# fp4 feed-forward: the subtraction that ends the rounding runs on GpSimd

### What is the reference?

```python
def fp4_quant_dequant(x):
    xb = x.reshape(shape[:-1] + (shape[-1] // BLOCK, BLOCK))
    scale = jnp.max(jnp.abs(xb), axis=-1, keepdims=True) / 6.0
    scale = jnp.maximum(scale, jnp.float32(1e-12))
    xn = xb / scale
    idx = jnp.searchsorted(_MID, jnp.abs(xn))
    q = _GRID[idx] * jnp.sign(xn) * scale      # grid 0, .5, 1, 1.5, 2, 3, 4, 6
    return q.reshape(shape)

def _L0_ffn_ref(x, w_gate, w_up, w_down):
    gate = fp4_linear(x, w_gate)               # both operands through fp4_quant_dequant
    y = fp4_linear(x, w_up)
    h = jax.nn.silu(gate) * y
    return fp4_linear(h, w_down)
```

### What does the change do?

The last step of the rounding, the subtraction of the big number, leaves VectorE. GpSimd does it in front of its product with the scale, and waits for its own subtraction through a semaphore. Since the big numbers now live longer, x and the two pairs of h have a buffer each in place of one for all.

```diff
-        self.expo, self.big = sb("expo", [P, width], I32), sb("big", [P, width])
+        self.expo, self.bigs = sb("expo", [P, width], I32), bigs or [sb("big", [P, width])]
...
-    def rounded(self, src, kind):
-        for k in range(self.LAST):
-            ins = self.step(k, src, kind)
-        return ins
+    def lifted(self, src, kind):
+        for k in range(self.LAST - 2):
+            self.step(k, src, kind)
+        self.ch.settle()
+        return self.nc.vector.scalar_tensor_tensor(src, src, 1.0 - 2.0 ** -23, self.bigs[kind][0:src.shape[0], 0:src.shape[1]], ALU.mult, ALU.add)
...
+    bigs = [sb(n, [P, 2 * FFN]) for n in ("x_big", "h_big0", "h_big1")]
+    x_lowered, h_lowered = sem("x_lowered"), sem("h_lowered")
...
             def inputs(b):
                 pool.wait_ge(x_rounded, b + 1)
+                nc.gpsimd.tensor_tensor(xs[:], xs[:], bigs[0][:, 0:S], ALU.subtract).then_inc(x_lowered, 1)
+                pool.wait_ge(x_lowered, b + 1)
                 FourBits.scaled(nc.gpsimd, scales[0], xs[:], xq[:].rearrange("p t d -> p (t d)")).then_inc(xq_ready, 1)
 
             def hidden(b, pair):
                 n = pair[0] // 2
                 pool.wait_ge(h_rounded, b * 2 + n + 1)
+                nc.gpsimd.tensor_tensor(pair_of(h, pair), pair_of(h, pair), bigs[1 + n][:], ALU.subtract).then_inc(h_lowered, 1)
+                pool.wait_ge(h_lowered, b * 2 + n + 1)
                 FourBits.scaled(nc.gpsimd, scales[1 + n], pair_of(h, pair), pair_of(hq, pair)).then_inc(hq_ready, 1)
...
-                four.rounded(xs[:], 0).then_inc(x_rounded, 1)
+                four.lifted(xs[:], 0).then_inc(x_rounded, 1)
...
-                four.rounded(pair_of(h, pair), 1 + pair[0] // 2).then_inc(h_rounded, 1)
+                four.lifted(pair_of(h, pair), 1 + pair[0] // 2).then_inc(h_rounded, 1)
```

More of the change, by code:

```diff
@@ L439, with __init__ @@
     LAST = 8
-    def __init__(self, nc, sb, ch, width, scales):
+    def __init__(self, nc, sb, ch, width, scales, bigs=None):
         self.nc, self.ch, self.scales = nc, ch, scales
-        self.expo, self.big = sb("expo", [P, width], I32), sb("big", [P, width])
+        self.expo, self.bigs = sb("expo", [P, width], I32), bigs or [sb("big", [P, width])]
         self.amax, self.inv = (sb(n, [P, width // QB]) for n in ("amax", "inv"))
@@ L464, in step @@
         am, sc, iv = self.amax[0:p, 0:nb], self.scales[kind][0:p, 0:nb], self.inv[0:p, 0:nb]
-        ex, bg = self.expo[0:p, 0:n], self.big[0:p, 0:n]
+        ex, bg = self.expo[0:p, 0:n], self.bigs[kind][0:p, 0:n]
         if k:
@@ L1112, in _ @@
             step, settle = ch.step, ch.settle
-            four = FourBits(nc, sb, ch, 2 * FFN, scales)
+            four = FourBits(nc, sb, ch, 2 * FFN, scales, bigs)
             def inputs(b):
@@ L1147, in _ @@
             with v.Fori(0, B - 1) as b:
-                ch.enter(b, 1 + 3 * (four.LAST - 1))
+                ch.enter(b, 1 + 3 * (four.LAST - 2))
                 inputs(b + 1)
```

### What does the profiler show before the change?

One profiled execution on the slowest core, in us unless ns is written; L12 is line 12 of the kernel. 1 busy time (PEld: TensorE's weight loads), 2 busy tenths in 40 slices (PEclk: granted clock), 3 DMA queues, 4 the chain that ended last, 5 costly groups with the idle time before them and its releaser, 6 DMA issues. The chain is left out here.

```text
span 660.9 us, 8929 instructions
## 1 busy us (share of the span) xinstructions
PE 482.4 (73%) x2476; PEld 325.0 (49%) x2488; DVE 437.0 (66%) x1052; ACT 214.0 (32%) x448; POOL 145.1 (22%) x148
## 2 busy tenths in 40 slices
PE   3447798898989746787722489544699799999970
PEld 2131443443434324555511365214555699999970
DVE  5789596877859778888878547679533345444533
ACT  1211334243344211222100255372222155555530
POOL 3345100000000111112311000003077423344330
PEclk9965699999999957876755579756599989999995
DMA  6679000000000000000000000003992201111105
GB/s 195 68 176 204 17 2 3 1 1 2 0 12 2 0 1 0 0 0 0 1 0 0 0 0 1 1 0 79 189 359 69 56 22 44 47 45 41 46 19 190
DMA packets 39954, 31.33 MB, mean 47 GB/s; under 512 B 11676, under 2 KB 34535, under 8 KB 39797
## 3 DMA queue, kind: packets, MB, share of 16 engines
q1 hardware_dynamic: 37397, 26.70, 17.4%
q0 software_dynamic: 2528, 4.30, 2.1%
HBM read 20.86 MB, written 10.38 MB: 47 GB/s over the span
## 5 line engine op out<-in xcount | busy, mean ns | idle before, releaser
L802 ACT ACTIVATE attend_probs<-attend_ps_s 128x512 f32<-128x512 f32 x80 | 47.1, 595 | 69.9 <-PE attend_ps_s L666 57.5
L1939 DVE TENSOR_TENSOR experts_hT<-experts_sg,experts_ps_u 128x512 f32<-128x512 f32 x39 | 26.8, 687 | 61.7 <-ACT experts_sg L1822 61.7
L906 DVE SCALAR_TENSOR_TENSOR attend_probs<-attend_probs,attend_ps_l 128x512 f32<-128x512 f32 x70 | 47.8, 682 | 29.5 <-PE attend_ps_l L679 16.6
L689 PE MATMUL attend_ps_o<-attend_probs,attend_v_own 128*128 128x512 f32 x128 | 66.6, 601 | 0.8 <-DVE attend_probs L906 0.6
L1762 PE MATMUL experts_ps_g<-experts_xT,experts_c 128*128 128x128 f32 x312 | 62.0, 281 | 1.3 <-ACT experts_xT L1818 1.3
L1763 PE MATMUL experts_ps_u<-experts_xT,experts_c 128*128 128x128 f32 x312 | 61.8, 280 | 0.0
L1689 POOL DMA_INDIRECT outputs_by_rank<-experts_y_sb,experts_x_in x39 | 43.2, 1107 | 79.1 <-ACT experts_y_sb L1826 78.1
L861 DVE TENSOR_REDUCE attend_top<-attend_ps_p 128x2 f32<-128x308 f32 x112 | 50.5, 474 | 2.4 <-PE attend_ps_p L650 1.2
L1762 PEld LDWEIGHTS experts_ps_g<-experts_xT,experts_c 128*128 128x128 f32 x312 | 48.7, 197 | 1.9 <-ACT experts_xT L1818 1.9
L1763 PEld LDWEIGHTS experts_ps_u<-experts_xT,experts_c 128*128 128x128 f32 x312 | 48.7, 197 | 0.0
L1773 PE MATMUL experts_ps_y<-experts_c,experts_hT 128*128 128x128 f32 x312 | 43.3, 282 | 0.5 <-DVE experts_hT L1939 0.5
(11 more groups left out here) (362 smaller groups left out, 1008.6 us busy)
## 6 DMA issues: line engine op xcount, KB each, us to landing
experts_w<-in_L_ffn_w_e SPq DMA_DIRECT2D x2, 2048.0 KB, 21.6
att_qs<-q_pieces SPq DMA_DIRECT2D x24, 128.0 KB, 6.2
tokens_by_expert<-experts_blank SPq DMA_DIRECT2D x1, 2535.0 KB, 18.8
experts_x_in<-tokens_by_expert SPq DMA_DIRECT2D x39, 65.0 KB, 1.8
experts_w<-in_L_ffn_w_e SPq DMA_DIRECT2D x8, 256.0 KB, 6.9
experts_back<-outputs_by_rank SPq DMA_DIRECT2D x8, 256.0 KB, 4.1
q_pieces<-project_qp SPq DMA_DIRECT2D x4, 384.0 KB, 6.2
att_sel_f<-in_c_sel SPq DMA_DIRECT2D x1, 1280.0 KB, 5.4
```

The lines of the kernel that those rows point to most:

```text
L689: nc.tensor.matmul(ps_o[:, half, :], v, probs[:, c % W, :], start=(c % TH == 0), stop=(c % TH == TH - 1)).then_inc(probs_used, 1)
L802: nc.scalar.activation(probs[:, c % W, :], ps_s[:, c % 2, :], ACT.Exp).then_inc(probs_ready, 1)
L906: nc.vector.scalar_tensor_tensor(probs[:, c % W, :], probs[:, c % W, :], 1.0, floor_bank(c, following), ALU.min, ALU.max).then_inc(probs_c ...
L1939: nc.vector.tensor_tensor(hT[:, r % R, :], sg[:, r % R, :], ps_u[:, r % 2, :], ALU.mult).then_inc(h_ready, 1)
```

### What were the times without the change?

| what | value |
|---|---|
| time, median of 3 runs | 664.59 us (662.49 to 665.2) |
| span of the profiled execution | 660.9 us |
| DVE (VectorE) busy in the span | 437.0 us, 66% |
| PE (TensorE) busy in the span | 482.4 us, 73% |
| POOL (GpSimd) busy in the span | 145.1 us, 22% |
| from 282.0 to 302.5 us, about one turn of the loop | DVE 18.24, PE 15.93, ACT 4.61, POOL 3.83 us busy of 20.50 |

### What happened to the run time?

The edit hardly moved the run time (+0.43%).

| | before | after |
|---|---|---|
| time, median of 20 runs each | 663.38 us | 666.19 us |
| span of the profiled execution | 660.9 us | 664.2 us |
| DVE busy in the span | 437.0 us | 432.6 us |
| POOL busy in the span | 145.1 us | 163.4 us |

The ratio after to before is 1.0043, with a 95% interval of 1.0029 to 1.0057: slower by 2.8 us; the interval is clear of 1, and the change is under half a per cent. The forecast was 665.4 us, with a range of 663.0 to 668.6; it added 0.8 us to a kernel before taken at 664.59 us.

A forecast was written before the change was run, and what follows sets the result against it. The prediction took the stage as not bound by VectorE alone, which waits 1.43 us per batch for ScalarE behind the x chain. Two batches at +0.3 us, start -0.2, end +0.4 sum to +0.8: 665.4 us, range 663.0 to 668.6.

The forecast's parts named there:

- The step that VectorE waits for ScalarE at the second gated product: In each batch VectorE waits 1.43 us there for ScalarE; the x chain grows 0.5 us and saved VectorE time lengthens the wait.
- The cost on GpSimd: Estimated time of the moved subtractions on GpSimd, at 2.2 ns per element: 1.12 us for x, 1.55 us for a pair of h.
- The step that the copy of xs slips in between the two GpSimd instructions: After the first pair's narrowing: copy ends 1.9 us behind it, scale operation held until 3.4 us against 3.6 before; gain 0.2 us.
- The way to slower that was named: Copy waits for both GpSimd instructions: 1.4 us more in each of two batches, together 3.5 us, 668.9 us; slower by over 0.5%: 0.16.
- The start: Beginning of the stage: 0.5 - 0.9 + 0.2, a change of -0.2 us.
- The end: End of the stage: 0.5 - 0.9 - 0.9 + 1.7, a change of +0.4 us.

### Why was the prediction right, and where its sum was not?

**The cause of the measured 2.8 us.** It is, for the greater part, the subtraction on x. With the subtraction on x alone moved to GpSimd the kernel was 2.4 us slower (ratio 1.0036, 1.0012 to 1.0060). With the subtraction on h alone moved, twice as many instructions and each longer, nothing changed that two series could show (1.3 us and 0.0 us faster). x is at the head of the chain that ends VectorE's wait for its gated products. GpSimd needs 1.27 us for what VectorE did in 0.69, and the hand-over adds 0.08, so the chain is about 0.6 us longer in each of four batches. Part of this the relief on h gives back: with x alone moved the two turns of the loop, from one addition of an output to the next, were 0.67 and 0.33 us longer, with both moved 0.40 and 0.21 us. The rest of what VectorE saved stands in front of that same wait: over the stage the wait for ScalarE grew from 7.7 to 14.7 us. A second cost is VectorE being held while GpSimd works; it is told below.

**The step that VectorE waits for ScalarE at the second gated product, so that the relief does not come back: right.** VectorE had nearly a full turn of work, 18.2 us of 20.5, and still the relief was not a gain. But the wait is only 1.43 us deep. With the subtraction on no engine the kernel was 7.2 us faster (ratio 0.9891): the x chain shortened with it, and TensorE ran at a mean granted clock of 0.91 in a turn against 0.75. The relief is real where the chain in front of the wait shortens too; how much of the 7.2 us is the clock's is not shown.

**The cost on GpSimd, 1.12 us for x and 1.55 us for a pair of h: a little low.** They took 1.27 and 1.68 us. The estimate divided a 2048-element instruction by its length and left the fixed part out: 1684 - 1266 ns for 192 elements is 2.18 ns each, which leaves, by estimate, 0.15 us for the start. The Trainium skill, GPSIMD Engine Reference, section 3.1, gives 4497 against 2293 ns for the same addition of 2048 elements on the two engines, a ratio of 1.96; this trace has 1684 against 891 ns, 1.89. A product whose scale is repeated along blocks of 16 is quicker, 1399 ns for 704 elements.

**The step that the copy of xs slips in between the two GpSimd instructions, and that the small scale operation is held: right to about a tenth.** The copy ended 2.0 us behind VectorE's rounding of the pair, where 1.9 was forecast, and the operation, which ended with the GpSimd product, 3.3 us behind it, where 3.4 was. Turns took 20.87 and 20.68 us against 20.47: 0.40 and 0.21 us more, where 0.3 was forecast. The way to slower that was named, the copy waiting for both, did not happen.

**The start, forecast at -0.2 us: this step failed.** Measured from the stage's start in the two profiled executions, the second batch's x left GpSimd 2.3 us late. The terms of the forecast give 0.5 - 0.9 + 0.2 + 0.5 = +0.3 us there. Up to the end of the first addition they give -0.2 + 0.5 - 0.9 = -0.6 us, and 1.8 us more were measured. Two things were missed. Holding was counted at 0.2 us and was 1.1 us: the scale operation took 0.80 us in place of 0.52, and the product on xs took 1.55 in place of 0.69. It reads two SBUF operands, and I had counted only copies and operations with a scalar as held. And the granted clock of TensorE rose from 0.50 to 1.00 3.2 us later than in the execution before (15.5 against 12.3 us after the stage's start), which held back the second gated product by about 0.8 us. With x of the first batch put back on VectorE it rose as late (15.1 us), and with h alone moved as early as before (12.2 us), though both do the same work on the first x; so this difference between executions cannot be laid to the change.

**The end, forecast at +0.4 us: short by one hold.** In the last batch, with no wait in front of the last narrowing (the rounding of a pair of h on VectorE), the stage lost 1.5 us from the third addition to the last, where the forecast's terms there, a narrowing 0.9 us shorter and 1.7 us on GpSimd, give 0.8. Of the 1.5 us, 0.87 us is GpSimd's longer work (1.68 + 0.08 - 0.89) and 0.65 us is the scale operation again, held to 0.84 us from 0.19.

**Luck in the number.** The forecast added 0.8 us to a kernel before of 664.59 us, the median of three runs; over twenty runs it is 663.38 us. The time forecast is off by 0.8 us, but the change is off by 2.0 us, 2.8 in place of 0.8. The low base of the longer series took 1.2 us off the miss. Direction and mechanism in the turns were right, the size of the whole was not.

**What holding costs.** The kernel before with idle GpSimd time filled by equal subtractions that nobody reads, behind each product with the scale, was 1.4 us slower (ratio 1.0021, 1.0002 to 1.0040), and runs sorted by a like granted clock differ by 2.5 to 3.7 us. So contention alone can cost this much; what part of the change's loss it is, is not shown, since the holds fall on other instructions there. The Trainium skill, SBUF — State Buffer, section "SBUF: two separate sides", says that the two engines share one port pair under an exclusive lock for the whole instruction, that VectorE asks for it in a two-port mode or with two SBUF inputs, and that the loser blocks. The changed kernel's trace agrees: the product on xs held to 1.55 us has two SBUF inputs, while the block maximum that ran beside GpSimd just before, with one input, kept its 0.69 us. By that rule the first batch's product would have been in the sum.

**What stays open.** How the 2.8 us split between chain and holding, and between first batch and turns: with x of the first batch back on VectorE the kernel was 1.1 us slower than before (0.9993 to 1.0039), which allows either. Whether the parts add up: 2.4 us for x and 0.6 us back for h make 1.8, which the intervals of x alone (0.8 to 4.0 us) and of the change (1.9 to 3.8 us) do not tell from 2.8. And what part goes with the clock: of 48 runs of the kernel before, 13 had a mean granted clock of 0.83 or more, at 661 us on average against 664 for the others, while none of the 20 runs of the changed kernel was above 0.827.

### What carries over to other kernels?

Before moving work off a busy engine, find the wait in its turn and what ends it: work that stands ahead of that wait is free to stay, and work inside the chain that ends it should not go to an engine that takes longer for it. Here the subtraction on h could move at no measured cost and no gain, and the one on x could not. When GpSimd takes on SBUF work, list every VectorE instruction that will run beside it and has two SBUF inputs, or is a copy or an operation with scalars: in these traces such instructions, once started beside a GpSimd instruction, ended with it or up to 0.55 us behind it, even one on 32 elements per partition. Then ask which of them stand ahead of a wait: the scale operation held to 0.70 us there cost nothing.

### What did the runs show of the hardware?

An operation on 32 elements per partition took 0.80 us in place of 0.18 while GpSimd was in the middle of an instruction, and ended with it; the profile shows the held instruction as busy and long, not as idle time. When GpSimd waits on its own semaphore between two instructions, about 0.08 us, a held VectorE copy got in there, and the second GpSimd instruction was only 0.06 us longer for it (1.44 against 1.38). With h alone on GpSimd the runs fell in groups by the mean granted clock, 658.5 to 660.3 us at 0.840 to 0.843 and 664.0 to 664.7 us at 0.824 to 0.834: the spread that goes with the clock in one and the same program is larger than the change under study. In an execution with h alone on GpSimd TensorE turned the third batch's x in 0.66 us at a granted clock of 1.00 (2.4 GHz), and in the kernel before in 1.11 us at 0.50 (1.2 GHz).
